# Regrouped matmuls, shorter gathers and reordered engine queues in a fused graph network kernel

### What does this kernel compute?

```python
x = _layernorm(x + gcn_gcn(x))       # two convolutions: relu(segment_sum((h@W)[src]*dis[src]*dis[dst], dst)+b), loops added
x = _layernorm(x + appnp(x))         # 10 times: h = 0.9*segment_sum((h*norm_src)[src], dst)*norm_dst + 0.1*h0
x = _layernorm(x + mpnn(x))          # 3 times: m = relu([x[dst],x[src],attr]@msg_w+b); x = relu([x, segment_sum(m, dst)]@upd_w+b)
x = _layernorm(x + attention(x))     # att = relu([x[src],x[dst]]@W_lin.T+b); softmax over each dst; weighted segment_sum @ W_out.T
```

### Which lines change?

- Counting: for one of the two sorted lists ScalarE makes the row of the high part with Sign instead of VectorE; both high rows become steps, whose sums TensorE differences at the end with two small matrices. The one-hot buffer is five deep instead of four. The table's second block is stored from 64 partitions, in two pieces, and its four last partitions go with the first piece, where it was 68 partitions in two pieces. The copies of x go in pieces of 2496 rows and one rest, where they were 2500.
- All gathers: the last super-block, which holds padding alone, is gathered with 16 rows in each DMA instead of 128.
- `appnp_pass`: GpSimd takes its indices from the resident list, without a load of them into a buffer, and its loop is unrolled.
- `gcn1`, `gcn2`: the sum of X and AG is no longer taken by VectorE; TensorE multiplies both into one bank, and VectorE scales the product in PSUM. `gcn1` copies its rows to SBUF by ScalarE; `gcn2` scans its totals with max and needs no mask product.
- `appnp_end`: the addition of X is a second matmul by a scaled centring matrix, in place of a VectorE operation.
- `attend`: TensorE does state and aggregate of a super-block, then the messages of the one before, then flips the rows of the next, then centring and variance; ScalarE and VectorE are reordered to match.

```diff
+FEW = 16
+
+
+def rows_of(n):
+    return FEW if n >= FULL else P
...
-        UNR = 4
+        UNR = 5
...
+            def by_scalar(c, k):
+                return k == 1
...
+                    quarter = LO // 4
+                    pieces = [[(0, P, i * quarter, quarter)] for i in range(4)] + \
+                             [[(P, 64, i * 2 * quarter, 2 * quarter)] for i in range(2)]
+                    pieces[0].append((P + 64, HI - P - 64, 0, LO))
...
-                    for i, (b, part) in enumerate(pieces):
+                    for i, piece in enumerate(pieces):
                         loads_of(early + i // 2, i % 2)
-                        parts, width = min(P, HI - b * P), LO // (4 if b == 0 else 2)
-                        some = slice(part * width, (part + 1) * width)
-                        sp.dma_start(node_table[b * P * LO:(b * P + parts) * LO, 0:NF]
-                                     .rearrange("(p l) f -> p l f", l=LO)[:, some, :],
-                                     ntab[0:parts, b * LO:(b + 1) * LO, :][:, some, :]).then_inc(stored, 16)
+                        for r0, parts, l0, width in piece:
+                            b, p0 = r0 // P, r0 % P
+                            sp.dma_start(node_table[r0 * LO:(r0 + parts) * LO, 0:NF]
+                                         .rearrange("(p l) f -> p l f", l=LO)[:, l0:l0 + width, :],
+                                         ntab[p0:p0 + parts, b * LO + l0:b * LO + l0 + width, :]).then_inc(stored, 16)
...
+                            r = rows_of(2 * t + u)
                             for q in range(2 * QJ):
                                 nc.gpsimd.indirect_dma_start(
-                                    out=G[:, u, q, 0:D], out_offset=None, in_=x[:, :],
-                                    in_offset=bass.IndirectOffsetOnAxis(ap=idx_dst[:, c + q:c + q + 1], axis=0),
+                                    out=G[0:r, u, q, 0:D], out_offset=None, in_=x[:, :],
+                                    in_offset=bass.IndirectOffsetOnAxis(ap=idx_dst[0:r, c + q:c + q + 1], axis=0),
...
-                                hold(pe, (S["onehot"], t * (4 * HC) + (c * 2 + k + 1) + CREDIT))
+                                hold(pe, (S["onehot"], t * (4 * HC) + (c * 2 + k + 1) + CREDIT),
+                                     *([(S["stepped"], t * (2 * HC) + steps_by(c, k) + CREDIT)] if by_scalar(c, k) else []))
...
+                    pe.wait_ge(steps_out, 4)
+                    for k in range(2):
+                        for b in range(2):
+                            last = nc.tensor.matmul(psH[k][b][:], step_up[:], sq[:, k, b * LO:(b + 1) * LO],
+                                                    start=True, stop=(b == 1))
+                            if b == 0:
+                                last = nc.tensor.matmul(psH[k][b][:], step_on[:], sq[:, k, LO:2 * LO], start=False, stop=True)
+                    last.then_inc(counts_ok, 1)
...
+                    XR = N_NODES // (2 * HT) // 16 * 16
+                    rest = slice(2 * HT * XR, N_NODES)
...
+                            nc.scalar.activation(oh[:, c % UNR, 1, LO:LO + 2 * P], ramp[:, 0:2 * P], ACT.Sign,
+                                                 bias=less[:, 1, bass.DynSlice(t * (2 * HC) + c, 1)]
+                                                 ).then_inc(S["stepped"], 1)
...
+                    def half_iteration(t, u, tp, up):
+                        steps(t, u, range(HC // 2))
+                        if tp is not None:
+                            out_of_bank(tp, up, True)
+                        steps(t, u, range(HC // 2, HC))
+
+                    act.preload_act_table_set("sqrt_and_others")
+                    act.wait_ge(split_ok, 1)
+                    act.dma_start(node_table[rest, NF:NF + D], x[rest, :]).then_inc(S["xcopied"][0], 16)
+                    half_iteration(0, 0, None, None)
+                    half_iteration(0, 1, 0, 0)
+                    with act.Fori(1, HT) as t:
+                        half_iteration(t, 0, t - 1, 1)
+                        half_iteration(t, 1, t, 0)
...
-                                nc.vector.tensor_scalar(oh[:, n % UNR, k, 0:LO], ramp[:], lo[:, k, bass.DynSlice(col, 1)],
-                                                        None, ALU.is_equal)
-                                nc.vector.tensor_scalar(oh[:, n % UNR, k, LO:LO + 2 * P], ramp[:, 0:2 * P],
-                                                        hi[:, k, bass.DynSlice(col, 1)], None,
-                                                        ALU.is_equal).then_inc(S["onehot"], 1)
+                                last = nc.vector.tensor_scalar(oh[:, n % UNR, k, 0:LO], ramp[:],
+                                                               lo[:, k, bass.DynSlice(col, 1)], None, ALU.is_equal)
+                                if not by_scalar(n, k):
+                                    last = nc.vector.tensor_scalar(oh[:, n % UNR, k, LO:LO + 2 * P], ramp[:, 0:2 * P],
+                                                                   hi[:, k, bass.DynSlice(col, 1)], 2.0, ALU.is_gt, ALU.mult)
+                                last.then_inc(S["onehot"], 1)
...
-                            hold(sp, (S["scaled"], freed2(t, u, 1)))
-                            sp.dma_start(I[:, u, :], idx_src_gl[:, bass.DynSlice((2 * t + u) * 2 * QJ, 2 * QJ)]
-                                         ).then_inc(S["idx"][u], 16)
...
-                    with pool.Fori(0, NS // 2) as t:
+                    for t in range(NS // 2):
                         for u in range(2):
-                            hold(pool, (S["idx"][u], t * 16 + 16), (S["scaled"], freed2(t, u, 1)))
+                            c = (2 * t + u) * (2 * QJ)
+                            hold(pool, (S["scaled"], freed2(t, u, 1)))
+                            r = rows_of(2 * t + u)
                             for q in range(2 * QJ):
                                 nc.gpsimd.indirect_dma_start(
-                                    out=G[:, u, q, :], out_offset=None, in_=tin[:, :],
-                                    in_offset=bass.IndirectOffsetOnAxis(ap=I[:, u, q:q + 1], axis=0),
+                                    out=G[0:r, u, q, :], out_offset=None, in_=tin[:, :],
+                                    in_offset=bass.IndirectOffsetOnAxis(ap=idx_src_gl[0:r, c + q:c + q + 1], axis=0),
...
-                            tail = {"gcn2": "b_read", "gcn1": "agg_s"}.get(kind, "msg")
+                            tail = {"gcn2": "b_read", "gcn1": "agg_s"}.get(kind, "scanned")
...
-                            mm("mm", psM, [(W1b[:], at(Y))], ["u"], ["read"])
+                            mm("mm", psM, [(W1b[:], at(X)), (W1b[:], at(AG))], ["v0", "agg_d", "agg_s"], ["read"])
                         if kind == "gcn2":
-                            mm("mm", psM, [(W2b[:], at(Y))], ["u"], ["read"])
+                            mm("mm", psM, [(W2b[:], at(X)), (W2b[:], at(AG))], ["agg_d", "agg_s"], ["read"], ["state"])
...
-                                mm("cent", psM, [(center[:], at(Y))], ["y"], ["read"] if kind == "appnp_end" else [])
+                                if kind == "appnp_end":
+                                    mm("cent", psM, [(grown[:], at(X)), (center[:], at(Y))], ["u1"], ["read"], ["state"])
+                                else:
+                                    mm("cent", psM, [(center[:], at(Y))], ["y"])
...
-                            ac("relu", at(H), bank(psM), ACT.Relu, B1, ["mm"], ["v"])
+                            ac("relu", bank(psM), bank(psM), ACT.Relu, B1, ["u"])
+                            for u, h in units:
+                                hold(act, (S["v"], md(t, u, h)), (S["xkept"][u], kept_at(t)))
+                                nc.scalar.copy(XO[:, u, cols(h)], psM[u][h][:]).then_inc(S["kept_v"], 1)
                         if kind == "gcn2":
-                            ac("relu", at(H), bank(psM), ACT.Relu, B2, ["mm"], ["b_flip", "scanned"])
+                            ac("relu", bank(psM), bank(psM), ACT.Relu, B2, ["u"])
...
-                            ac("msg", at(MG), bank(psT), ACT.Relu, BM + nxt, ["msg_mm"], ["scanned"])
+                            ac("msg", bank(psT), bank(psT), ACT.Relu, BM + nxt, ["msg_mm"])
...
+                        nc.vector.tensor_scalar(grown[:], center[:], 1.0 + ALPHA, None, ALU.mult).then_inc(S["grown"], 1)
...
-                            if i < len(units):
+                            if i < len(units) and kind != "gcn2":
...
-                                    op0=ALU.mult, op1=ALU.add).then_inc(S["agg_d"], 1)
+                                    op0=ALU.mult, op1=ALU.max if kind == "gcn2" else ALU.add).then_inc(S["agg_d"], 1)
...
-                            for one in units:
-                                ve("u1", tt(at(Y), at(AG), at(X), ALU.add),
```

(134 more changed lines are left out.)

105 lines of the change are left out of this document (66 added, 39 removed).

### What did one profiled run look like?

The page is one execution under the profiler, slowest core; times in us unless marked ns, Lnnn a source line. Parts: engine busy times, 40 slices in busy tenths (PEclk is TensorE's granted clock), DMA queues, the critical chain, the costliest instruction groups (busy, mean ns, idle before and its releaser), DMA issues. The chain is left out here.

```text
span 10767.3 us, 159812 instructions
## 1 busy us (share of the span) xinstructions
PE 7161.3 (67%) x25980; PEld 4427.5 (41%) x25980; DVE 6045.1 (56%) x9500; ACT 3874.9 (36%) x7917; POOL 7297.4 (68%) x7207
## 2 busy tenths in 40 slices
PE   6813244566676767676767676753677888877798
PEld 2412222334454545454544444542333434323476
DVE  7813388788544544454445444543676444455698
ACT  0111122355333333333333333320454434355566
POOL 5747688666676767676767676767665767665466
PEclk9955566677776766676667676765788999999765
DMA  6665677777322222222222222233776777667532
GB/s 98 114 58 120 122 213 219 206 235 231 93 77 71 77 70 77 71 76 70 76 71 76 71 76 71 76 90 89 191 213 194 225 205 226 212 218 228 169 120 86
DMA packets 1211863, 1421.30 MB, mean 132 GB/s; under 512 B 595524, under 2 KB 842674, under 8 KB 1211631
## 3 DMA queue, kind: packets, MB, share of 16 engines
q1 hardware_dynamic: 706735, 934.43, 30.0%
q0 software_dynamic: 230208, 233.91, 11.6%
q10 hardware_dynamic: 274800, 251.76, 7.8%
HBM read 889.95 MB, written 560.78 MB: 135 GB/s over the span
## 5 line engine op out<-in xcount | busy, mean ns | idle before, releaser
L845 POOL DMA_INDIRECT G<-tab,I x3600 | 3450.2, 958 | 1365.1 <-issue 1074.4
L878 DVE TENSOR_TENSOR_SCAN ST<-K,ST,psT 64x512 f32<-64x512 bf16 x900 | 1143.9, 1271 | 565.2 <-PE psT L927 505.1
L927 PE MATMUL psT<-ident,M 128*64 128x128 f32 x3600 | 782.9, 376 | 838.9 <-issue 753.2
L1231 POOL DMA_INDIRECT G<-tab,idx_src_gl x800 | 974.2, 1218 | 371.2 <-issue 246.5
L1631 POOL DMA_INDIRECT G<-tab,idx_src_gf x800 | 785.1, 981 | 461.4 <-issue 247.6
L927 PEld LDWEIGHTS psT<-ident,M 128*64 128x64 f32 x3600 | 518.1, 151 | 1078.6 <-issue 986.0
L860 DVE TENSOR_TENSOR M<-G,a_src 128x256 f32<-128x256 f32 x900 | 358.4, 425 | 834.6 <-DMA G<-tab,I 819.8
L1819 DVE TENSOR_TENSOR_SCAN ST<-KW,ST,psG 64x512 f32<-64x512 bf16 (+1 forms) x300 | 384.7, 1282 | 614.6 <-ACT psG L1744 562.9
L934 PEld LDWEIGHTS psB<-ident,ST 64*128 64x128 f32 x3600 | 497.8, 210 | 439.0 <-issue 439.0
L934 PE MATMUL psB<-ident,ST 64*128 64x64 f32 x3600 | 637.9, 311 | 56.6 <-issue 56.6
L1231 POOL DMA_INDIRECT G<-tab,idx_src_gf x400 | 471.1, 1178 | 251.4 <-PE psT L1267 130.7
(11 more groups left out here) (274 smaller groups left out, 16776.6 us busy)
## 6 DMA issues: line engine op xcount, KB each, us to landing
tab<-SR ACTq DMA_DIRECT2D x550, 256.0 KB
X<-state_X SPq DMA_DIRECT2D x199, 512.0 KB, 3.5
TOT<-totT SPq DMA_DIRECT2D x300, 256.0 KB, 5.4
state_X<-XO SPq DMA_DIRECT2D x150, 512.0 KB
K<-maskF SPq DMA_DIRECT2D x450, 128.0 KB, 2.9
G<-tab,I POOLq DMA_INDIRECT x3600
tab<-SR SPq DMA_DIRECT2D x200, 256.0 KB
XS<-state_X SPq DMA_DIRECT2D x100, 512.0 KB
```

What stands on the lines that cost most here:

```text
L845: nc.gpsimd.indirect_dma_start(out=G[:, u, q, :], out_offset=None, in_=tin[:, :], in_offset=bass.IndirectOffsetOnAxis(ap=I[:, u, q:q + 1], ...
L878: nc.vector.tensor_tensor_scan(out=ST[:, u, h * HALF:(h + 1) * HALF], data0=K[:, u, h * HALF:(h + 1) * HALF], data1=psT[h][0:D, :], initia ...
L927: last = nc.tensor.transpose(psT[h][0:D, :].rearrange("f (p j) -> f j p", j=QJ)[:, j, :], M[:, h * QJ + j, :], ident[:])
L1231: nc.gpsimd.indirect_dma_start(out=G[:, u, q, D:P], out_offset=None, in_=tab[tab_in][:, :], in_offset=bass.IndirectOffsetOnAxis(ap=idx_all ...
```

### How fast was the old version?

| | |
|---|---|
| median of 3 runs | 10773.78 us (10773.02 to 10795.57) |
| the profiled execution, its own time | 10769.02 us |
| its span in the profile | 10767.3 us |
| mean granted TensorE clock | 0.731 of full speed |
| busy: PE, PEld, DVE, ACT, POOL | 67%, 41%, 56%, 36%, 68% |

### What did the forecast say?

It took no single engine as the bound and summed pass by pass, each with its own limit: -90 - 25 - 30 - 30 + 60 + 50 - 25 = -90 us, giving 10684 us, range 10570 to 10775.

### Did it help?

The edit hardly moved the run time (-0.39%).

The changed kernel takes 10742.8 us, median of 6 runs (10732.84 to 10750.72), against 10783.48 us (10773.02 to 10800.96) for the kernel before: ratio 0.9961, 95% interval [0.9948, 0.9974], 41 us or 0.4% faster.

What follows compares the result with a forecast made beforehand.

Steps and rivals of the forecast that it cites:

- the direction: Whole program: faster by over 0.2% at chance 0.80, within 0.2% at 0.08, slower at 0.12.
- the gains in stores and gathers: Counting's table store 90 us less, index loads of nine `appnp_pass` 25 us less, 16-row gathers over all passes 30 us less.
- the losses of `gcn2` and `appnp_end`: Second matmul on TensorE: `gcn2` 60 us more over 25 iterations, `appnp_end` 50 us more.
- the 55 us of gain: `gcn1` 30 us less from relieving VectorE, `attend` 25 us less from reordering.
- The store: End of counting: table pieces of 64 partitions spread over more DMA engines, shortening SyncE's two stalls; about 90 us less.
- The gathers: Nine `appnp_pass` without the index load: 25 us less; 16-row gathers over all passes: 30 us less.
- The second matmul: TensorE gets 4.7 us more an iteration in `gcn1` and `gcn2`, uncovered in `gcn2` (60 us more); `appnp_end` 50 us more.
- 30 us less: `gcn1`: VectorE loses one 684 ns operation for each of four units, 2.7 us an iteration; pass 30 us shorter.
- its 25 us: `attend`: reordering fills TensorE's wait before centring but puts aggregate copies ahead of the roots; 25 us less.

### Why the direction was right and the size wrong

**The main cause.** The kernel became only 41 us faster because 171 us of gains and 146 us of losses nearly cancel (25 us between the two profiled executions, 41 us between the medians). The largest loss is the second matmul term in `gcn1`, `gcn2` and `appnp_end`: with that term alone left out of the changed kernel, so that its sums lack X, the three passes took 235 us less and the program 10509.76 us, in one run; with the three passes put back as before, the program took 10601.07 us. The largest gain is the table's store: with the new pieces alone, put into the kernel before, the program took 63 us less (10710.94 against 10774.18 us). The prediction put 145 us on the gains in stores and gathers, where 171 us came, and 110 us on the losses of `gcn2` and `appnp_end`, where 112 us came. The step that failed is the 55 us of gain that it booked in `gcn1` (30) and `attend` (25): they lost 15 and 18 us, 88 us from the forecast.

That the direction came out right is in part luck: of the 171 us, 37 us in the counting stretch come from parts of the change for which the prediction had, but for the short last gathers, no term, and without them the kernel would have been about level with the one before.

**The store: right, a little too large.** The prediction read two stalls of 59.7 and 50.8 us in SyncE's queue behind pieces of 68 partitions and expected 90 us. The stretch lost 109 us, but with the new pieces alone it lost 72. In the changed kernel the pieces of 64 partitions kept the queue for 12 to 13 us each, as those of 128 did. One reading under this term was wrong: the prediction had GpSimd's gathers end near the start of the second stall, at 698.12 us, but the last one starts 4 us into the first stall:

```profile
641.91 0.95 POOL L400 DMA_INDIRECT G<-in_x,idx_dst  x1 [0.30 <-issue]
```

So nearly all of both stalls lay open. The Trainium skill, page "DMA: Bandwidth & Descriptors", section "Why a DMA increments its semaphore by 16 and not by 1", says that a DMA uses the largest number of engines up to 16 that divides the slowest dimension of both sides, so by that rule 4 for 68 partitions and 16 for 64. The trace agrees in ratio: 50.8 us behind the last piece before against 11.7 us with the new pieces alone.

**The gathers: right in sum, not in its parts.** The prediction put 25 us on the index loads of the nine `appnp_pass` and 30 us on the short last gathers of all passes. The nine passes alone lost 54.5 us, 6 us each: 37 us between a pass's last gather and the next pass, 10 us before its first gather, where the index load went, and 8 us between. A gather of 16 rows keeps GpSimd nearly as long as one of 128; what shrank is the way to the data's use. Around one border of two passes, before and then changed:

```profile
5401.68 0.94 POOL L845 DMA_INDIRECT G<-tab,I  x1 [0.30 <-issue]
...
5409.10 0.76 DVE L860 TENSOR_TENSOR M<-G,a_src 128x256 f32<-128x256 f32 x2 [5.61 <-DMA G<-tab,I]
```

```profile
5313.69 0.84 POOL L916 DMA_INDIRECT G<-tab,idx_src_gl  x1 [0.30 <-issue]
...
5315.84 0.76 DVE L931 TENSOR_TENSOR M<-G,a_src 128x256 f32<-128x256 f32 x2
```

From the start of the last gather to VectorE's use of it 7.42 us went by before, and 2.15 us after, while the gather's own time fell by 0.1 us only. This is not the price of 128 rows as such. The last gather of the first super-block of the next pass, 128 rows in the kernel before, and its use:

```profile
5434.18 0.94 POOL L845 DMA_INDIRECT G<-tab,I  x1 [0.30 <-issue]
...
5436.70 0.76 DVE L860 TENSOR_TENSOR M<-G,a_src 128x256 f32<-128x256 f32 x2 [13.69 <-DMA G<-tab,I]
```

That is 2.52 us, and in the pass before it every super-block but the last took 2.4 to 4.9 us. Only the super-block of padding, whose edges all start at one padding node, landed late.

**The second matmul: right for `gcn2` and `appnp_end`, left out for `gcn1`.** The prediction said that TensorE's added term stands in `gcn2` between the flips and VectorE's first operation, where nothing covers it, and forecast 60 us more for `gcn2` and 50 for `appnp_end`; measured 40.3 and 71.5 us. VectorE's first operation of an iteration of `gcn2`, before and then changed:

```profile
2402.11 0.69 DVE L1428 TENSOR_TENSOR Y<-AG,X 128x512 f32<-128x512 f32 x1 [2.81 <-ACT AG L1328]
```

```profile
2417.17 0.70 DVE L1513 TENSOR_TENSOR psM<-psM,R 128x512 f32<-128x512 f32 x1 [6.19 <-PE psM L1334]
...
2418.88 0.70 DVE L1513 TENSOR_TENSOR psM<-psM,R 128x512 f32<-128x512 f32 x1 [1.02 <-PE psM L1334]
```

The wait grew from 2.81 to 6.19 us, and three waits of 1.02 us for the next units follow it. VectorE was relieved and now waits. TensorE just before:

```profile
2415.19 1.02 PE L1334 MATMUL psM<-X,W2b 128*128 128x512 f32 x2
...
2416.05 1.02 PE L1334 MATMUL psM<-AG,W2b 128*128 128x512 f32 x2
```

The added term takes 0.86 us a unit here, from start to start, not the 1.17 us of the prediction. The rest of the longer first wait comes because VectorE's first operation now stands behind the product, and the product behind the flips of all four units, where its sum could start after the first copy. With the added term alone left out, `gcn2` took 77 us less than in the changed kernel and `appnp_end` 85 us less, 3.1 and 3.4 us an iteration, and both were faster than before the change, by 37 and 13 us. In `appnp_end` the added term also meets the slow start of TensorE behind a wait:

```profile
7803.60 2.04 PE L1334 MATMUL psM<-X,grown 128*128 128x512 f32 x2 [5.42 <-issue]
7805.43 1.91 PE L1334 MATMUL psM<-Y,center 128*128 128x512 f32 x2
...
7808.50 1.02 PE L1334 MATMUL psM<-Y,center 128*128 128x512 f32 x2
```

After 5.42 us of idleness the first pairs take 2.04, 1.91 and 1.52 us, the later ones 1.02 us. The centring of four units takes from 7803.60 to 7812.79, 9.2 us, where it took from 7780.60 to 7785.69, 5.1 us, before, behind a wait of 5.31 us.

For `gcn1` the failing step was "30 us less": it counted VectorE's saved operation as time won and took the second matmul for covered, though it charged the same matmul in `gcn2`. Left out, that term alone is worth 73 us: the pass then took 633.5 us, where it took 706.7 in the changed kernel and 691.5 before. Before, iterations of 24 to 30 us came in turn, the short ones near the gathers' pace: 16 gathers of 1218 ns and 308 ns of issue, the means of this pass and `appnp_end`, make 24.4 us. After the change each iteration takes 27.3 us and GpSimd waits for the flips, 3.89 us in one of them, so the limit is the chain through TensorE. Without the second term an iteration takes 24.3 us.

**`attend`: wrong sign.** Expected were 25 us less, from a filled wait before centring; the stretch took 18 us more. The filling happened: before, TensorE stood still three times a step for about 1.2, 0.7 and 0.8 us, and after the change only once. But that one wait is 2.46 us long, and the granted clock (third figure from the right in the windows of 1 us) falls in every step, in nearly all of them right behind this wait:

```profile
9566.06 2.04 PE L1741 MATMUL psM<-X,Wu 128*128 128x512 f32 x2 [2.46 <-DVE XO L1947]
```

```profile
9565.00:9566.00 1.00, 0.00 (x0) 0.00 (x0) 0.69 (x1) 0.91 (x3) 0.70 (x2) 1.00 0.03 4
9566.00:9567.00 1.00, 0.94 (x1) 0.50 (x2) 0.39 (x1) 0.52 (x1) 0.88 (x1) 0.50 0.23 74
...
9568.00:9569.00 1.00, 1.00 (x3) 0.48 (x2) 0.00 (x0) 0.00 (x0) 0.69 (x2) 0.50 0.67 234
```

From 9566 to 9569 the clock is 1.2 GHz, and the state and aggregate products, on which everything of the step hangs, run at half speed. Before, 32 of 49 steps took 12.7 us at full clock and 17 took 14.4 us with a fall, 13.3 us on average; after, each takes 13.7 us. So a fall costs 1.7 us, and without one a step of the new order would take about 12.0 us, an estimate from these steps. That is 0.7 us less than before, some 35 us in 49 steps, so the filled waits did win time; but 32 steps more with a fall, at 1.7 us each, took 54 us back. Putting ScalarE's copies of the aggregate behind its roots for the layer norm confirms the price: 13 of 49 steps then keep 2.4 GHz and take 11.5 to 11.9 us, and those with one fall mostly 13.2 us; the program took 10719.48 us. A long wait is not the only way to a fall: in the kernel before, no wait of TensorE in `attend`, its start apart, was over 1.5 us, and yet the clock fell again and again, as here behind one of 0.67 us:

```profile
9551.61 1.92 PE L1664 MATMUL psG<-XO,WlT 128*128 128x512 f32 x2 [0.67 <-issue]
```

The prediction named the copies ahead of the roots, but the failing step is that its 25 us put the granted clock at nothing. The Trainium skill, page "TensorE: Matmul & The Clock Gate", section "HAM oscillation — how this bites in real kernels", describes a clock that drops in every repetition because each has a wait; the trace agrees, with 2.04 against 1.02 us for the same pair of matmuls, though the page's waits are for DMAs and longer than the 2.46 us here.

What stays open: whether the lighter one-hot work or the copies of x gives the last 37 us of counting, why the gathers of padding landed so late with 128 rows, and what decides in which steps of `attend` the clock falls.

### What carries over to other kernels?

Before an operation is moved from a busy engine to a less busy one, look at what the receiving engine is doing at that point of the iteration: here TensorE, busy for two thirds of the time, was already what VectorE waited for at the start of each iteration. Taking 12.8 us of every 54 from VectorE (46.29 to 33.51 us) at the price of a second matmul made `gcn2` 40 us longer; the same relief without that matmul made it 37 us shorter. When waits of TensorE are filled or gathered into one, count the steps in which the granted clock falls before and after: here a fall cost 1.7 us and ate more than the filled waits won. And splitting a store of 68 partitions into 64 and 4 gave 63 us here by itself, the whole change 41.

### What did the runs show of the hardware that was not expected?

- A gather of padding with 16 rows instead of 128 keeps GpSimd for 0.84 instead of 0.94 us; its data is used 2.15 instead of 7.42 us after its start. Gathers of 128 other rows were used 2.4 to 4.9 us after theirs.
- The length of one wait of TensorE did not tell whether its clock would fall. In `attend` first pairs of matmuls ran in 1.10 us behind a wait of 2.46 us in three steps of the changed kernel and in 2.04 us behind the same wait in nearly all others; with ScalarE's copies behind the roots they ran in 1.10 to 1.89 us behind 2.00 us. A step with one fall was 1.7 us longer in both kernels where steps without one exist (14.4 against 12.7, 13.2 against 11.5 us).
- Where VectorE had less work the gathers of the same rows went faster: in counting 998 instead of 1093 ns on average, in `gcn2` 1066 instead of 1178 ns, and 1172 ns again with the three passes put back as before. Which of VectorE's operations does it was not tried.
